# A gated linear-attention layer with routed experts: keys projected first, the gate in its own PSUM bank, the keys-values product last, scatters and padding spread

**Trace summary.** How to read it: one execution, slowest core, us unless ns; L and a number is a source line. 1 busy time by engine, 2 the same in 40 slices (tenths; PEclk the granted TensorE clock), 3 DMA queues, 4 the chain that set the end, 5 groups by cost and what they waited for, 6 DMA issues and landing times. The chain is left out here.

```text
span 1638.2 us, 46800 instructions
## 1 busy us (share of the span) xinstructions
PE 1535.1 (94%) x18592; PEld 1084.4 (66%) x18592; DVE 947.1 (58%) x2387; ACT 405.3 (25%) x896; POOL 862.4 (53%) x1051
## 2 busy tenths in 40 slices
PE   5998999999999999999999999999975999999896
PEld 3776677777767677777777777767753555565454
DVE  6655565666666665656666665656662333333487
ACT  1121222122222222122222122121212444444211
POOL 6443555556464565555465555555443444444465
PEclk9998999999999999999999999999987999999998
DMA  5011100000000100000000100000002222222354
GB/s 187 2 32 42 34 9 28 12 24 15 21 15 22 34 7 30 12 24 15 21 15 21 35 7 30 12 25 14 16 21 62 65 68 68 65 68 68 100 180 148
DMA packets 57892, 68.64 MB, mean 42 GB/s; under 512 B 10160, under 2 KB 42290, under 8 KB 57424
## 3 DMA queue, kind: packets, MB, share of 16 engines
q1 hardware_dynamic: 48336, 45.90, 9.1%
q0 software_dynamic: 8480, 17.13, 3.3%
q10 hardware_dynamic: 864, 2.63, 0.5%
HBM read 37.48 MB, written 28.66 MB: 40 GB/s over the span
## 5 line engine op out<-in xcount | busy, mean ns | idle before, releaser
L504 POOL TENSOR_TENSOR qd<-q_sb,q_decay 128x512 f32<-128x512 f32 (+3 forms) x512 | 427.0, 865 | 387.8 <-ACT q_sb L435 382.0
L435 ACT ACTIVATE q_sb<-ps_qg,bq_sb 128x512 f32<-128x512 f32 x128 | 87.9, 687 | 659.6 <-PE ps_qg L244 659.6
L1038 POOL DMA_INDIRECT y_dram<-ye,xs x136 | 133.6, 982 | 154.2 <-DVE ye L1027 143.5
L788 DVE TENSOR_TENSOR att<-ps_a,mask 128x512 int32<-128x512 int32 x256 | 164.6, 685 | 46.0 <-PE ps_a L270 46.0
L253 PEld LDWEIGHTS ps_kv<-wv_sb,xnT 128*128 128x128 f32 x1024 | 124.7, 192 | 94.0 <-DVE kd L622 94.0
L799 DVE SCALAR_TENSOR_TENSOR state<-state,pw,ps_s 64x256 f32<-64x256 f32 x256 | 122.6, 479 | 105.4 <-PE ps_s L288 103.6
L634 DVE TENSOR_TENSOR v_sb<-ps_kv,bv_sb 128x512 f32<-128x512 f32 x128 | 88.3, 690 | 142.2 <-PE ps_kv L253 142.2
L559 POOL DMA_INDIRECT xs_dram<-erows,slot x128 | 126.3, 987 | 68.8 <-issue 34.9
L253 PE MATMUL ps_kv<-wv_sb,xnT 128*128 128x128 f32 x1024 | 145.6, 285 | 7.6 <-DVE kd L622 7.6
L305 PE MATMUL ps_y<-wo_sb,og 128*128 128x128 f32 x1024 | 146.4, 286 | 0.0
L244 PE MATMUL ps_qg<-xnT,wq_sb 128*128 128x512 f32 x256 | 143.4, 642 | 1.0 <-issue 1.0
(11 more groups left out here) (184 smaller groups left out, 2162.8 us busy)
## 6 DMA issues: line engine op xcount, KB each, us to landing
xs<-xs_dram SPq DMA_DIRECT2D x144, 66.0 KB, 1.8
state<-y_dram SPq DMA_DIRECT2D x16, 512.0 KB, 3.7
x_in<-x SPq DMA_DIRECT2D x16, 256.0 KB, 3.4
x_res<-x SPq DMA_DIRECT2D x16, 256.0 KB, 3.2
x_dram<-erows SPq DMA_DIRECT2D x16, 256.0 KB, 2.8
kbar<-x_dram SPq DMA_DIRECT2D x16, 256.0 KB, 3.9
out<-v_sb SPq DMA_DIRECT2D x16, 256.0 KB, 2.2
xs_dram<-pad SPq DMA_DIRECT2D x39, 66.0 KB, 1.9
```

The source lines that it names most:

```text
L504: last = pool.tensor_tensor(qd[a][:, u], q_sb[:, u, :, BL * a:P], decay, ALU.mult)
L788: dve.tensor_tensor(att[:, h].bitcast(I32), ps_a[h][:].bitcast(I32), mask[:].unsqueeze(1).to_broadcast([P, NB, P]), ALU.bitwise_and)\
L1038: pool.indirect_dma_start(out=y_dram, out_offset=bass.IndirectOffsetOnAxis(xs[:, v, P:P + 1].bitcast(U32), 0), in_=ye[:, v, :], in_offset= ...
```

**Timings so far.**

- time, median of 3 runs: 1640.55 us
- profiled execution, its own time: 1639.9 us
- its span: 1638.2 us
- TensorE busy: 1535.1 us (94%)
- VectorE busy: 947.1 us (58%)
- GpSimd busy: 862.4 us (53%)
- ScalarE busy: 405.3 us (25%)
- scatters of rows (L559): 128, mean 987 ns each
- TensorE busy from 680 to 1180 us: 495.54 of 500 us, granted clock 1.00
- TensorE busy from 1180 to 1240 us: 39.40 of 60 us, granted clock 0.82

**Computes.**

```python
Q, K, V = xn @ WQ.T + bQ, xn @ WK.T + bK, xn @ WV.T + bV      # per head, 64 wide
gate = silu(xn @ Wg.T + bg)
def step(h, qkv):                                              # over the 1024 tokens
    q, k, v = qkv
    h = alpha[None, :, :, None] * h + k[:, :, :, None] * v[:, :, None, :]
    o = jnp.einsum('bhi,bhij->bhj', q, h)
    return h, o
y = (o * gate).reshape(...) @ WO.T + bO
x = layernorm(x + (x + y))
w, idx = top_k(softmax(x @ rw + rb), 2)                        # two of eight experts
x = layernorm(x + shared(x) + sum of w * expert(x))
```

**Change tried.** Six things are altered. The gate is projected into a bank of its own (`ps_g`, the former `ps_s`), and the keys-values product goes into the first half of the keys' and values' bank. The keys are projected before the queries, and wait for the state update that reads that bank. In `scores` the transposes of the keys stand ahead of the waits for masks and queries. In `outputs` the keys-values product comes last, and VectorE gates before it updates the state. The scatters go two per pair over four pairs, the last two in the next group's first pair. The 31 padding transfers are spread over the groups, and the state memsets move: one to VectorE at the start, one to GpSimd in the fourth pair.

```diff
-            for i in range(PADS - 1):
-                sp.dma_start(xs_dram[...], pad[:]).then_inc(padded, 16)
             for g in range(1, G - 1):
                 group(g)
+                padding((PADS - 1) * (g - 1) // (G - 2), (PADS - 1) * g // (G - 2))
...
             def project_q(n, p):
-                pe.wait_ge(gate_done, n)
+                pe.wait_ge(q_done, n)
                 pe.matmul(ps_qg[:], wq_sb[:, p, :], flat(xnT), start=True, stop=True).then_inc(q_ready, 1)
-            def project_kgv(n, p):
+            def project_k(n, p, states):
                 pe.wait_ge(v_done, n)
+                pe.wait_ge(state_done, states)
                 pe.matmul(flat(ps_kv), wk_sb[:, p, :], flat(xnT), start=True, stop=True).then_inc(k_ready, 1)
-                pe.wait_ge(q_done, n + 1)
-                pe.matmul(ps_qg[:], wg_sb[:, p, :], flat(xnT), start=True, stop=True).then_inc(g_ready, 1)
+            def project_gv(n, p):
+                pe.wait_ge(gate_done, n)
+                pe.matmul(flat(ps_g), wg_sb[:, p, :], flat(xnT), start=True, stop=True).then_inc(g_ready, 1)
                 pe.wait_ge(kd_done, n + 1)
                 for b in range(NB):
                     last = pe.matmul(ps_kv[:, b, :], xnT[:, b, :], wv_sb[:, p, :], start=True, stop=True)
...
             def scores(n, u):
+                pe.wait_ge(kd_done, n + 1)
+                for b in range(NB):
+                    last = pe.transpose(ps_t[:, b, :], kd[:, u, b, :], ident[:])
+                last.then_inc(kT_ready, 1)
                 pe.wait_ge(a_masked, 2 * n + 2)
                 pe.wait_ge(qd_done, n + 1)
-                pe.wait_ge(kd_done, n + 1)
-                for b in range(NB):
-                    last = pe.transpose(ps_t[:, b, :], kd[:, u, b, :], ident[:])
-                last.then_inc(kT_ready, 1)
...
             def outputs(n, p, u, half):     # state part first, unchanged
-                pe.wait_ge(kbar_done, n + 1)
                 pe.wait_ge(v_done, n + 1)
-                ... keys-values product into ps_s ...
                 pe.wait_ge(a_masked, 2 * n + 4)
                 ... masked scores by values into ps_o ...
                 last.then_inc(o_ready, 1)
+                pe.wait_ge(kbar_done, n + 1)
+                pe.wait_ge(v_done, n + 1 + (p < NP - 1))
+                for b in range(NB):
+                    for h in range(2):
+                        own = slice(DH * h, DH * h + DH)
+                        last = pe.matmul(kv_flat[own, DH * b:DH * b + DH], kbar[:, u, b, own], v_sb[:, u, b, own],
+                                         start=True, stop=True, skip_group_check=True)
+                last.then_inc(kv_ready, 1)
...
                     scores(n, u)
                     if p < NP - 1:
+                        project_k(n + 1, p + 1, n)
                         project_q(n + 1, p + 1)
-                        project_kgv(n + 1, p + 1)
+                        project_gv(n + 1, p + 1)
...
                     pe.wait_ge(xnT_done, g + 2)
+                    project_k(n + 1, 0, n + 1)
+                    project_o(g, n, p, u)
                     project_q(n + 1, 0)
-                    project_o(g, n, p, u)
-                    project_kgv(n + 1, 0)
+                    project_gv(n + 1, 0)
...
-            for half in range(HALVES):
-                pool.memset(state_of[half][:], 0.0).then_inc(state_zero, 1)
...
                     if p >= RANKS and not first:
-                        scatter(g - 1, [3 * (p - RANKS) + i for i in range(3) if 3 * (p - RANKS) + i < NB * TOPK])
+                        scatter(g - 1, range(2 * (p - RANKS), 2 * (p - RANKS) + 2))
+                    if p == 0 and g > 1:
+                        scatter(g - 2, range(2 * (NP - RANKS), NB * TOPK))
+                    if p == 3 and first:
+                        pool.memset(state_of[1][:], 0.0).then_inc(state_zero, 1)
...
             reciprocal_root(z_shifted, z_stats, G - 1, mv1, ve1, rstd1, zneg, zbias, z_rstd)
+            scatter(G - 2, range(2 * (NP - RANKS), NB * TOPK))
             second_weights(G - 1)
             scatter(G - 1, range(NB * TOPK))
...
             for i in range(2):
                 dve.memset(ps_a[i][:], 0.0).then_inc(a_masked, 1)
+            dve.memset(state_of[0][:], 0.0).then_inc(state_zero, 1)
             x_statistics(0)
...
-                        next_state()
+                        gated()
                         ...
-                        gated()
+                        next_state()
```

More of the change, by code:

```diff
@@ L144, in attention_and_experts @@
         ps_a = [ps(f"ps_a{i}", [P, NB, P]) for i in range(2)]
-        ps_t, ps_s, ps_o, ps_y = (ps(n, [P, NB, P]) for n in ("ps_t", "ps_s", "ps_o", "ps_y"))
+        ps_t, ps_g, ps_o, ps_y = (ps(n, [P, NB, P]) for n in ("ps_t", "ps_g", "ps_o", "ps_y"))
+        kv_flat = ps_kv[:].rearrange("p b t -> p (b t)")
         consts, x_loaded, xres_loaded = sem("consts"), sem("x_loaded"), sem("xres_loaded")
@@ L213, in group, with padding @@
                 save(g)
+            def padding(first, last):
+                for i in range(first, last):
+                    sp.dma_start(xs_dram[NEXP * REGION + P * i:NEXP * REGION + P * i + P, :], pad[:]).then_inc(padded, 16)
             group(0)
             sp.wait_ge(pool_tables, 1)
-            for i in range(PADS - 1):
-                sp.dma_start(xs_dram[NEXP * REGION + P * i:NEXP * REGION + P * i + P, :], pad[:]).then_inc(padded, 16)
             for g in range(1, G - 1):
                 group(g)
+                padding((PADS - 1) * (g - 1) // (G - 2), (PADS - 1) * g // (G - 2))
             residual(G - 1)
@@ L242, in project_q @@
             def project_q(n, p):
-                pe.wait_ge(gate_done, n)
-                pe.matmul(ps_qg[:], wq_sb[:, p, :], flat(xnT), start=True, stop=True).then_inc(q_ready, 1)
-            def project_kgv(n, p):
-                pe.wait_ge(v_done, n)
-                pe.matmul(flat(ps_kv), wk_sb[:, p, :], flat(xnT), start=True, stop=True).then_inc(k_ready, 1)
-                pe.wait_ge(q_done, n + 1)
-                pe.matmul(ps_qg[:], wg_sb[:, p, :], flat(xnT), start=True, stop=True).then_inc(g_ready, 1)
+                pe.wait_ge(q_done, n)
+                pe.matmul(ps_qg[:], wq_sb[:, p, :], flat(xnT), start=True, stop=True).then_inc(q_ready, 1)
+            def project_k(n, p, states):
+                pe.wait_ge(v_done, n)
+                pe.wait_ge(state_done, states)
+                pe.matmul(flat(ps_kv), wk_sb[:, p, :], flat(xnT), start=True, stop=True).then_inc(k_ready, 1)
+            def project_gv(n, p):
+                pe.wait_ge(gate_done, n)
+                pe.matmul(flat(ps_g), wg_sb[:, p, :], flat(xnT), start=True, stop=True).then_inc(g_ready, 1)
                 pe.wait_ge(kd_done, n + 1)
@@ L256, in scores @@
             def scores(n, u):
-                pe.wait_ge(a_masked, 2 * n + 2)
-                pe.wait_ge(qd_done, n + 1)
                 pe.wait_ge(kd_done, n + 1)
@@ L263, in scores @@
                 last.then_inc(kT_ready, 1)
+                pe.wait_ge(a_masked, 2 * n + 2)
+                pe.wait_ge(qd_done, n + 1)
                 for b in range(NB):
@@ L313, in _ @@
             pe.wait_ge(xnT_done, 1)
+            project_k(0, 0, 0)
             project_q(0, 0)
             pe.wait_ge(consts, ALL_CONSTS)
-            project_kgv(0, 0)
+            project_gv(0, 0)
             pe.wait_ge(spread_done, 1)
@@ L391, in _ @@
             pe.wait_ge(x1T_done, G)
+            pe.wait_ge(gate_done, G * NP)
             for b in range(NB):
-                last = pe.matmul(ps_s[:, b, 0:NEXP], x1T[:, b, :], rw_sb[:], start=True, stop=True)
+                last = pe.matmul(ps_g[:, b, 0:NEXP], x1T[:, b, :], rw_sb[:], start=True, stop=True)
             last.then_inc(lg_ready, 1)
@@ L403, in _ @@
             pe.wait_ge(table_step, 3)
-            pe.matmul(flat(ps_s)[:, 0:2 * SLOTS], ones[0:NEXP, :], passed[0:NEXP, :], start=True, stop=True)\
+            pe.matmul(flat(ps_g)[:, 0:2 * SLOTS], ones[0:NEXP, :], passed[0:NEXP, :], start=True, stop=True)\
               .then_inc(table_psum, 1)
@@ L437, in projections @@
                 act.wait_ge(og_done, at_least(n - 1))
-                act.activation(flat(gate[:, u]), ps_qg[:], ACT.Silu, bias=bg_sb[:, p:p + 1]).then_inc(gate_done, 1)
+                act.activation(flat(gate[:, u]), flat(ps_g), ACT.Silu, bias=bg_sb[:, p:p + 1]).then_inc(gate_done, 1)
             act.dma_start(flat(wq_sb), wq).then_inc(qk_loaded, 16)
@@ L669, in _ @@
             then(dve.tensor_copy(to_end[:, :, 3], pw[:, 5, 0]))
+            dve.tensor_copy(spread, to_end[:].unsqueeze(3).to_broadcast([P, NP, NBL, BL])).then_inc(spread_done, 1)
             dve.wait_ge(small_loaded, 16 * len(small))
+            k_decayed(0, 0, 0)
             dve.wait_ge(consts, ALL_CONSTS)
-            dve.tensor_copy(spread, to_end[:].unsqueeze(3).to_broadcast([P, NP, NBL, BL])).then_inc(spread_done, 1)
-            k_decayed(0, 0, 0)
```

(11 more changed lines are left out.)

**After the run.** The edit hardly moved the run time (+0.19%).

The changed kernel takes 1643.51 us, the median of 20 runs (1640.74 to 1648.76), beside 1641.07 us for the kernel before. The ratio is 1.0019, with a 95% interval of 1.0011 to 1.0027: slower, by 2 to 3 us. The profiled execution took 1643.79 us with a span of 1642.0 us.

The account below looks back on a forecast made before the run. TensorE was taken as nearly always busy in the attention stage, so only its bubbles count: pairs -12, boundaries +25, start -5.5, stage's end +4, sum +11.5 us, giving 1652 us, range 1638 to 1662.

Parts of the forecast that it names:

- The boundary: 15 group ends: stall for decayed queries grows 0.8 to about 2.0 us, keys wait 0.4 us more; 25 us lost.
- The spread padding is off the path: The padding transfers, spread over the groups by the change, were said not to affect the time; no term in the sum.
- The pairs: Pairs inside groups: at most 0.25 us saved each, VectorE taking part back; 0.75 us a group, 12 us over 16.
- The start: Ahead of the first normalisation: both state memsets, 6.98 us, leave GpSimd; about 5.5 us gained.
- The stage's end: End of the attention stage: the last normalisation waits for two late scatters standing before it; about 4 us lost.
- The strongest way to the other side: Inner pairs gain 28 us, boundaries cost only 18 us, start's gain kept, no end loss: 1629 us; faster given 0.17.

**Why the prediction held in its range and missed in its size.**

The prediction was 1652 us, 11.5 us slower, with a range of 1638 to 1662. The kernel became slower, but by 2 to 3 us. The main cause of the outcome: about 35 us of savings (10 at the padding, 19 in the pairs, 5 at the start) were paid back by the new order at the group boundary, which puts the query projection behind the keys and an output projection. With the queries put first again at the boundary and nothing else changed, the kernel took 1599.89 us, 43.6 us less than the changed kernel. The misplaced projection turned a gain of some 41 us into a loss of 2 or 3. Three terms of the forecast missed: the padding, put at nothing, gave 10.3 us; the pairs, put at 12 us, gave 19.2; and the fall of the clock behind the longer stalls, of which the forecast says nothing, cost 9.7.

- **The boundary, forecast at +25 us: right.** The forecast said that GpSimd's decayed queries need 5.25 us from the start of the query projection and that 3.2 us of work are left to cover them, so the stall grows from 0.8 to 2.0 us. Measured were 5.30 us and a stall of 2.09 us at each of the 15 boundaries; the stall before was 0.64 us in the trace, not 0.8. The wait of the keys projection for the state update was put at 0.4 us. At 14 boundaries it left TensorE idle for 0.2 us, at one for 0.49 us, and the projection starts 1.36 us behind the output projection ahead of it where the query projection started after 0.99 us, so 0.4 us is about what it costs. A boundary grew by 1.59 us on average, 23.9 us in all: the two waits cost 1.8 us, and the values, which no longer wait for the decayed keys there, give back 0.15 us.
- **"The spread padding is off the path": wrong, a step that failed.** In the kernel before, the 31 padding transfers were issued in one go and took 16.98 us of the queue; the next input's load stood behind them, VectorE's statistics behind the load, the decayed keys behind the statistics, and TensorE stood for 7.01 us and then ran at 1.2 GHz. One pair took 20.16 us where its fellows take 9.87: 10.3 us. The kernel before with only the padding spread took 1630.59 us; with the burst kept and two loads issued ahead of it 1629.34 us. The forecast gave no reason for its nothing. Its rows come from the start, an ordinary pair and a boundary in the middle of the stage, none from the place where the burst ran. The Trainium skill, in "DMA: Bandwidth & Descriptors", section "Issuing engines are not separate DMA queues", says that issuing from several engines saves only the issue time, "which is usually small relative to the DMA itself". This case shows where that is not small: 31 issues of about 0.55 us each cost 10.3 us of the kernel, while their 2 MB of traffic cost nothing.
- **The pairs, forecast at -12 us: right in kind, but the term was mis-sized.** The forecast said that a gate bank of its own and keys first take at most 0.25 us off a pair, and that VectorE, whose queue holds the decayed keys back where it has extra work, leaves 0.75 us a group. Each part is there: the gate projection now follows 0.85 us after the queries, the values 0.86 us after the gate, and an ordinary pair takes 8.56 instead of 8.82 us. It was wrong in how many pairs keep the gain. Over the groups the first, third, fifth and seventh pairs gained 6.0, 4.1, 4.1 and 4.3 us (the first without the stretches at half the clock); only the second, fourth and sixth changed by next to nothing (+0.1, -0.3, -0.6). In these three VectorE does hold the keys back: in one group of the trace the values start 1.03, 1.16 and 0.99 us after the gate. Together the pairs gave -19.2 us, 1.2 us a group and not 0.75. The Trainium skill, in the specifications at the head of "TensorE: Matmul & The Clock Gate", says that TensorE's queue pulls weight loads ahead of matmuls in flight. The trace agrees: where the gate projection no longer waits for the bank, its first weights are loaded 0.43 us after the start of the query projection, under that matmul, and the spacing falls to 0.86 us.
- **The price of the clock: missing from the sum.** After six of 15 boundaries the idle 2.1 us was followed by a stretch at a granted clock of 0.51, at 1.6 us each: +9.7 us. No boundary of the kernel before had it, with waits of 0.7 us at most, and none of the kernel with the queries first. The two missed terms, -10.3 and +9.7 us, nearly cancel, so the final error of 8 us is about the 7 us by which the pairs' gain was put too small. That the time lies inside the range is luck too: without the unforeseen price of the clock it would have been near 1634 us, below the range (an estimate, 1643.5 less 9.7 us).
- **The start, forecast at -5.5 us: right.** The first scores begin 5.0 us earlier, since GpSimd no longer clears both states ahead of the first normalisation.
- **The stage's end, forecast at +4 us: right.** The last normalisation waited for two late scatters, 4.4 us beyond its operand, and the rest behind the last scores took 4.7 us more (between executions this part varies by some 2 us). With the scatters alone put back as in the kernel before, it started 0.04 us after its operand was ready, the rest took 3.8 us less, and the kernel took 1640.64 us.

The strongest way to the other side named full gains of 28 us in the pairs and boundaries at 18 us. Neither came, and its time of 1629 us is added up wrongly: -28, +18 and -5.5 us give 1625 us. What kept the loss small were the padding, which the forecast put at nothing, and the larger gain in the pairs.

Not run: the gate's bank and the keys-first order were not tried apart, nor the move of the memsets alone; their shares are read from the traces, and the 5 us of the start rests on that reading alone. Whether the queries first at the boundary and the old split of the scatters add up was not tried either. What decides whether a given 2.1 us stall is followed by the lower clock stays open.

**What to carry to other kernels.**

Before moving an instruction on the bottleneck engine, follow its result through the other engines and count the work that is left to cover that chain. Here one projection moved behind two others raised the uncovered part of a 5.3 us chain from 0.64 to 2.09 us, 15 times, while inside a group the keys-first order left no wait for that chain. And look through the bottleneck engine's waits in each stage for the longest single one, not only at an ordinary iteration. In the attention stage a 7.0 us wait that occurs once, beside 0.7 us waits that occur 16 times, pointed to a burst of transfer issues ahead of a load in the same queue; putting two loads first was worth 0.8% of the kernel.

**What was not expected of the hardware.**

An idle stretch of about 2.1 us on TensorE was followed by 1.2 GHz six times in 15 in the changed kernel and five times in 15 with the old scatters, and by 2.4 GHz the other times, with the same work before and after. Each fall cost 1.6 us more, nearly as much as the stall. The stalls come every 74 to 76 us, and once the falls had begun, every second or third was followed by one (150 or 225 us apart). So a regular stall of this length has a price that only some of its occurrences pay.
